# Routing each image to its experts during the attention of the next one

## The edit

The routing of the first mixture becomes a class whose steps attention's engine programs call. In the turn of image i, TensorE centers the eight tiles of image i-1 in three groups (3, 3 and 2 tiles) through the one bank `gram_ps`, and later makes the prefix sums; ScalarE and VectorE do their steps between those of attention, and GpSimd scatters. Image 7 is routed after attention, with three banks. The loops over images are unrolled in Python. `rep` holds three groups of four heads instead of four groups, as a ring in the memory that the experts' weights take afterwards; they are loaded once the last convolution is done. The zeroing of the routed buffer (`rows0`) is issued at once at the first convolution of image 0, that of the other two buffers over the later images.

```diff
+REPS = 3
+CUTS = (0, 3, 6, TPI)
...
+class Router:
...
+    def center(self, pe, b, g, X, bank):
+        n = 3 * b + g
+        if n == 0:
+            pe.wait_ge(self.ready, 4)
+        if g > 0:
+            pe.wait_ge(self.summed, b * TPI + CUTS[g])
+            pe.wait_ge(self.taken, 2 * n)
+        for k, t in enumerate(range(CUTS[g], CUTS[g + 1])):
+            last = pe.matmul(bank[:, k * (C + E0):(k + 1) * (C + E0)], X[:, (b * TPI + t) * P:(b * TPI + t + 1) * P], self.rhs[:, :], start=True, stop=True)
+        last.then_inc(self.centered, 1)
+    def prefix(self, pe, b, bank):
+        pe.wait_ge(self.summed, (b + 1) * TPI)
+        pe.wait_ge(self.taken, 6 * (b + 1))
+        pe.wait_ge(self.chosen, 2 * b + 1)
+        E, places = E0, TPI * E0
+        for t in range(TPI):
+            pe.matmul(bank[:, (t + 1) * E:places + E].rearrange("p (t e) -> p t e", e=E), self.ones_b[:, :],
+                      self.both[:, t, None, :].broadcast_to([P, TPI - t, E]), start=(t == 0), stop=False)
+        pe.matmul(bank[:, E:places], self.upper_b[:, :], self.both[:, 1:, :].rearrange("p t e -> p (t e)"), start=False, stop=False)
+        pe.matmul(bank[:, 0:E], self.upper_b[:, :], self.both[:, 0, :], start=False, stop=True).then_inc(self.prefixed, 1)
...
+    def deviation(self, act, b, g, bank):
+        n = 3 * b + g
+        act.wait_ge(self.centered, n + 1)
+        if g == 0 and b > 0:
+            act.wait_ge(self.dev_ready, b)
+        for k, t in enumerate(range(CUTS[g], CUTS[g + 1])):
+            if b * TPI + t > 1:
+                act.wait_ge(self.summed, b * TPI + t - 1)
+            act.activation(self.squares[:, t % 2, :], bank[:, k * (C + E0):k * (C + E0) + C], ACT.Square,
+                           accum_out=self.ssq[:, t:t + 1]).then_inc(self.summed, 1)
+        if g == 2:
+            act.wait_ge(self.summed, (b + 1) * TPI)
+            act.activation(self.sdev[:, :], self.ssq[:, :], ACT.Sqrt, bias=self.eps[:, 0:1], scale=1.0 / C).then_inc(self.dev_ready, 1)
+    def scale_rows(self, act, b):
+        act.wait_ge(self.chosen, 2 * b + 2)
+        act.activation(self.expo[:, :, 0], self.expo[:, :, 1], ACT.Exp).then_inc(self.expd, 1)
+        for k in range(TPI):
+            row = self.xt[:, b % 2, k, 0:C]
+            act.activation(row, row, ACT.Copy, scale=self.rstd[:, k:k + 1]).then_inc(self.normed, 1)
...
+    def link(self, dve, ins):
+        self.n_steps += 1
+        ins.then_inc(self.step, 1)
+        dve.wait_ge(self.step, self.n_steps)
...
+    def take(self, dve, b, g, bank):
+        n, t0, t1 = 3 * b + g, CUTS[g], CUTS[g + 1]
+        dve.wait_ge(self.centered, n + 1)
+        dve.wait_ge(self.summed, b * TPI + t1)
+        if b >= 2 and g == 0:
+            dve.wait_ge(self.sent_again[b % 2], 16 * TPI * (b // 2))
+        tiles = bank[:, 0:(t1 - t0) * (C + E0)].rearrange("p (k c) -> p k c", c=C + E0)
+        dve.tensor_copy(self.xt[:, b % 2, t0:t1, 0:C], tiles[:, :, 0:C]).then_inc(self.taken, 1)
+        dve.tensor_copy(self.raw[:, t0:t1, :], tiles[:, :, C:]).then_inc(self.taken, 1)
+    def choose1(self, dve, b):
+        tiles = [P, TPI, E0]
+        dve.wait_ge(self.dev_ready, b + 1)
+        if b:
+            dve.wait_ge(self.normed, TPI * b)
+        self.link(dve, dve.reciprocal(self.rstd[:, :], self.sdev[:, :]))
...
+    def choose2(self, dve, b):
+        for k in range(TPI):
+            last = dve.max_index(self.best_i[:, k, :], self.best[:, k, :], self.logits[:, k, :])
+        self.link(dve, last)
+        self.link(dve, dve.tensor_copy(self.choice[:, :, :], self.best_i[:, :, 0:TOP]))
...
+    def choose3(self, dve, b):
+        tiles = [P, TPI, E0]
+        if b == 0:
+            dve.wait_ge(self.ready, 4)
+        if b:
+            dve.wait_ge(self.prefixed, b)
+        for j in range(TOP):
+            self.link(dve, dve.tensor_tensor(self.hot[:, j], self.number[:, None, :].broadcast_to(tiles), self.choice[:, :, j:j + 1].broadcast_to(tiles), ALU.is_equal))
+        dve.tensor_tensor(self.both[:, :, :], self.hot[:, 0], self.hot[:, 1], ALU.add).then_inc(self.chosen, 1)
+        dve.tensor_tensor(self.expo[:, :, 1], self.best[:, :, 1], self.best[:, :, 0], ALU.subtract).then_inc(self.chosen, 1)
...
+    def weigh(self, dve, b):
+        t = slice(b * TPI, (b + 1) * TPI)
+        dve.wait_ge(self.expd, b + 1)
...
+    def assign1(self, dve, b, bank):
+        link, count, blocks, fresh, end, used = self.link, self.count, self.blocks, self.fresh, self.end, self.used
+        places = TPI * E0
+        dve.wait_ge(self.prefixed, b + 1)
+        link(dve, dve.tensor_tensor(self.place[:, :, :], bank[:, 0:places].rearrange("p (t e) -> p t e", e=E0), self.per_tile(count[:, b]), ALU.add))
+        dve.tensor_tensor(count[:, b + 1], count[:, b], bank[:, places:places + E0], ALU.add).then_inc(self.placed, 1)
+        dve.wait_ge(self.placed, b + 1)
+        link(dve, dve.tensor_scalar(self.blocks_i[:, :], count[:, b + 1], float(P - 1), None, ALU.add))
...
+    def assign4(self, dve, b):
+        for j in range(TOP):
+            self.link(dve, dve.tensor_tensor(self.picked[:, :, :], self.place[:, :, :], self.hot[:, j], ALU.mult))
+            self.link(dve, dve.tensor_reduce(self.slot_f[:, j], self.picked[:, :, :], AX.X, ALU.add))
+        dve.tensor_copy(self.slot[:, b % 2], self.slot_f[:, :, :]).then_inc(self.slots_ready, 1)
+    def second(self, dve, b):
+        dve.wait_ge(self.sent[b % 2], 16 * TPI * (b // 2 + 1))
+        flag = self.xt[:, b % 2, :, C]
+        dve.tensor_scalar(flag, flag, -1.0, None, ALU.add).then_inc(self.dest_ready, 1)
...
+    def dispatch(self, pool, b, j):
+        if j == 0:
+            pool.wait_ge(self.slots_ready, b + 1)
+            pool.wait_ge(self.normed, TPI * (b + 1))
+        else:
+            pool.wait_ge(self.dest_ready, b + 1)
+        done = (self.sent if j == 0 else self.sent_again)[b % 2]
+        for t in range(TPI):
+            pool.indirect_dma_start(self.rows, bass.IndirectOffsetOnAxis(ap=self.slot[:, b % 2, j, t:t + 1], axis=0), self.xt[:, b % 2, t, :], None,
+                                    bounds_check=self.rows.shape[0] - 1, oob_is_err=False).then_inc(done, 16)
...
-        rep = sb("rep", [NDX * HD3, HEADS, PADLEN])
+        rep = big[0:NDX * HD3, 0:REPS * 4 * PADLEN].rearrange("p (g h n) -> p g h n", g=REPS, h=4)
...
                 def copies(b):
                     for hg in range(HG):
                         pad_ready.wait(sp, b, 4 + hg + 1)
+                        group = HG * b + hg
+                        if group >= REPS:
+                            conv_done.wait(sp, (group - REPS) // HG, 4 * ((group - REPS) % HG + 1))
                         for h in range(4):
                             for dx in range(NDX):
-                                sp.dma_start(rep[HD3 * dx:HD3 * (dx + 1), 4 * hg + h, :],
+                                sp.dma_start(rep[HD3 * dx:HD3 * (dx + 1), group % REPS, h, :],
                                              pad[SLOT * h + BASE[hg]:SLOT * h + BASE[hg] + HD3, hg, dx:dx + PADLEN]).then_inc(rep_in[hg].sem, 16)
-                with sp.Fori(0, B) as i:
-                    copies(i)
+                for b in range(B):
+                    copies(b)
+                conv_done.wait(sp, B - 1, 16)
+                for to, of in gated_loads(d, w12, w3):
+                    sp.dma_start(to, of).then_inc(w_in, 16)
+                sp.wait_ge(w_in, N_LOADS + 48)
             @block.gpsimd
             def _(pool):
                 pool.memset(pad[:, 0:2, :], 0.0).then_inc(zeroed, 1)
-                parts = clearing(d["zeros"], *scratch) if scratch else []
+                router.number_tokens(pool)
+                first, later = clearing(d["zeros"], scratch[0]), clearing(d["zeros"], *scratch[1:])
+                conv_done.wait(pool, 0, 1)
+                for to, of in first:
+                    pool.dma_start(to, of).then_inc(cleared, 16)
+                pool.wait_ge(cleared, 16 * len(first))
                 for b in range(B):
-                    conv_done.wait(pool, b, 1)
-                    for to, of in parts[b::B]:
-                        pool.dma_start(to, of).then_inc(cleared, 16)
-                pool.wait_ge(cleared, 16 * len(parts))
+                    if b < B - 1:
+                        conv_done.wait(pool, b + 1, 1)
+                        for to, of in later[b::B - 1]:
+                            pool.dma_start(to, of).then_inc(cleared, 16)
+                    router.dispatch(pool, b, 0)
+                    router.dispatch(pool, b, 1)
+                pool.wait_ge(cleared, 16 * (len(first) + len(later)))
+                router.all_sent(pool)
             @block.vector
             def _(dve):
...
                         divide(i - 1, 2, 1, False)
                         add(i - 1, 2, 0)
                     masks(i, 0)
-                    for u in range(16):
-                        conv(i, odd, u)
-                        if u == 1:
```

(166 more changed lines are left out.)

105 lines of the change are left out of this document (added).

## The program it belongs to

```python
# x: (8, 128, 32, 32), f32. ln_c, ln_t: (v - mean) / sqrt(var + eps) over the 128 channels
x = x + linear_attention(ln_c(x))        # qkv, 3x3 and 5x5 depthwise + grouped 1x1 branches, relu attention, projection
t = to_tokens(x)                         # 8 images x 1024 tokens x 128
t = t + moe0(ln_t(t))                    # 16 experts, the two best
x = from_tokens(t)
x = x + deformable_conv(ln_c(x))
t = t + moe1(ln_t(t))                    # 8 experts, the best one, limited capacity

def moe0(x):
    logits = einsum('bsd,de->bse', x, gate_w) + gate_b
    top_probs, top_idx = top_k(softmax(logits), 2)
    top_probs = top_probs / sum(top_probs)
    dispatch = sum(one_hot(top_idx, 16) * top_probs[..., None], axis=-2)
    hidden = silu(einsum('bsd,edh->bseh', x, w1)) * einsum('bsd,edh->bseh', x, w2)
    return einsum('bseo,bse->bso', einsum('bseh,eho->bseo', hidden, w3), dispatch)
```

## Baseline

| | |
|---|---|
| median of three runs | 2222.38 us |
| profiled execution, its own time | 2226.81 us |
| its span | 2225.0 us |
| mean granted TensorE clock | 0.884 |
| TensorE busy | 1684.8 us (76%) |
| VectorE busy | 1077.9 us (48%) |
| ScalarE busy | 736.7 us (33%) |
| GpSimd busy | 451.6 us (20%) |
| attention's last addition to X | starts at 901.93 us, 0.69 us long |
| loads of the routing stage | issued from 902.90 us; TensorE starts at 907.73 us |

### One profiled run, no edit

How to read it: one execution, slowest core, us unless ns; L and a number is a source line. 1 busy time by engine, 2 the same in 40 slices (tenths; PEclk the granted TensorE clock), 3 DMA queues, 4 the chain that set the end, 5 groups by cost and what they waited for, 6 DMA issues and landing times. The chain is left out here.

```text
span 2225.0 us, 45689 instructions
## 1 busy us (share of the span) xinstructions
PE 1684.8 (76%) x16564; PEld 897.4 (40%) x16565; DVE 1077.9 (48%) x2182; ACT 736.7 (33%) x1727; POOL 451.6 (20%) x459
## 2 busy tenths in 40 slices
PE   4999999999899999420189986575498995168853
PEld 2243434343434343220056654452355554134422
DVE  3454545453636363775044332640898855511118
ACT  2030303031212111441033332532587776423323
POOL 0000000000000000177545555300000003724432
PEclk8999999999999999655599999587799997589985
DMA  5643526261717170311122221522101100122213
GB/s 153 168 105 112 143 73 158 59 170 43 189 33 188 42 190 4 130 53 52 56 62 72 75 68 37 165 77 61 40 23 41 42 23 25 38 71 80 57 53 132
DMA packets 115352, 186.99 MB, mean 84 GB/s; under 512 B 21768, under 2 KB 86428, under 8 KB 112114
## 3 DMA queue, kind: packets, MB, share of 16 engines
q1 hardware_dynamic: 98896, 139.82, 24.9%
q0 software_dynamic: 15696, 43.50, 5.6%
q10 hardware_dynamic: 594, 1.24, 0.2%
HBM read 74.29 MB, written 55.93 MB: 59 GB/s over the span
## 5 line engine op out<-in xcount | busy, mean ns | idle before, releaser
L440 PE MATMUL attention_ps_a<-attention_rep,attention_tap 120*32 120x512 f32 x4096 | 448.9, 595 | 14.2 <-DMA attention_rep<-attention_pad 8.7
L440 PEld LDWEIGHTS attention_ps_a<-attention_rep,attention_tap 120*32 120x32 f32 x4096 | 146.9, 109 | 306.8 <-issue 289.5
L231 DVE TENSOR_SCALAR attention_att<-attention_ps_a,attention_consts 128x512 f32<-128x512 f32 x128 | 103.4, 808 | 239.5 <-PE attention_ps_a L440 239.5
L878 POOL DMA_INDIRECT rows<-r_xt,r_slot x192 | 187.4, 976 | 107.4 <-issue 56.4
L254 DVE RECIPROCAL attention_rs<-attention_sq 128x512 f32<-128x512 f32 x48 | 160.7, 3348 | 53.9 <-ACT attention_sq L356 53.1
L1113 POOL DMA_INDIRECT results<-gated_y,gated_dest x144 | 140.1, 973 | 153.3 <-ACT gated_y L1054 113.9
L191 POOL DMA_DIRECT2D rows<-in_zeros x13 | 6.9, 537 | 796.4 <-PE attention_ps_a L440 796.4
L1642 ACT ACTIVATE sample_spread<-sample_dist,sample_own 128x1024 f32<-128x1024 f32 x128 | 140.4, 1156 | 40.4 <-DVE sample_dist L1586 40.2
L991 PE MATMUL gated_ps_x<-moe_w,gated_xT 128*128 x296 | 141.5, 601 | 10.0 <-issue 7.8
L1691 PE MATMUL sample_ps_s<-sample_spread,sample_dist 64*32 64x64 f32 (+1 forms) x6144 | 118.9, 248 | 37.5 <-DVE sample_spread L1598 25.3
L1691 PEld LDWEIGHTS sample_ps_s<-sample_spread,sample_dist 64*32 64x32 f32 (+1 forms) x6144 | 104.3, 109 | 83.3 <-issue 82.8
(11 more groups left out here) (224 smaller groups left out, 2660.8 us busy)
## 6 DMA issues: line engine op xcount, KB each, us to landing
attention_rep<-attention_pad SPq DMA_DIRECT2D x640, 114.8 KB
rows<-in_zeros POOLq DMA_DIRECT2D x12, 1225.5 KB, 7.6
gated_xin<-rows SPq DMA_DIRECT2D x38, 258.0 KB, 2.9
k_yin<-results SPq DMA_DIRECT2D x16, 512.0 KB, 4.8
sample_image<-xrows SPq DMA_DIRECT2D x32, 256.0 KB, 4.5
moe_w<-in_moe_w SPq DMA_DIRECT2D x3, 2048.0 KB, 15.2
limited_xin_e<-rows SPq DMA_DIRECT2D x9, 645.0 KB, 4.5
X<-in_x SPq DMA_DIRECT2D x8, 512.0 KB, 11.6
```

Source lines behind the costliest of these rows:

```text
L231: dve.tensor_scalar(att[:, slot_of(odd, s), hg, j * HALF:(j + 1) * HALF], cv[j][:, :], bias[:, s, hg:hg + 1], floor[:, hg:hg + 1], ALU.add ...
L440: last = pe.matmul(rows16(cv[j][SLOT * h:SLOT * (h + 1), :]), taps[s - 1][:, 4 * hg + h, dy, :], src[:, :, 0:W], start=(dy == 0), stop=(dy ...
L878: pool.indirect_dma_start(rows, bass.IndirectOffsetOnAxis(ap=slot[:, j, t:t + 1], axis=0), xt[:, t, :], None, bounds_check=n_rows - 1, oob ...
```

## Forecast, written ahead of the run

Attention was taken as bound by TensorE, the routing behind it by GpSimd's 128 scatters; hiding seven of eight images' routing gains 148 us, less 17 of matmuls and 11 of waits: -120 us, so 2102 us, range 2082 to 2132.

## On the chip

Run time went down by 4.7%.

The changed kernel took 2118.94 us, the median of four runs (2114.15 to 2119.16), against 2221.64 us of the kernel before beside it (2220.09 to 2226.37): a ratio of 0.9529, 95% interval 0.9509 to 0.9549. It is 102.7 us faster by the medians; the two profiled executions, 2226.81 and 2118.85 us, lie 108.0 us apart, and their spans too.

A forecast was written before the change was run, and what follows sets the result against it.

The forecast's parts named there:

- the two terms for what attention pays: Attention, seven images: about 17 us of added matmuls on TensorE, and 11 us for steps that TensorE waits for.
- a tail of 47 us: Behind attention's end, last image's routing: some 22 us to the first scatter, then two lots of 8 scatters, each landing.
- the two sets: Last image's scatters behind attention: 8 (10 us), 2.3 us to land, 8 more (10 us), 2.3 us to land.
- 17 us of matmuls and 11 us of waits in seven turns: Attention: routing matmuls at full clock take half their old time, about 17 us; TensorE waits 1.5 us an image, 11.
- the ring costs nothing but in image 0, where the burst of clearing may delay copies: Attention's ring of three groups: no cost except image 0, where clearing may delay copies; no time given.
- The strongest way to the other side: Attention: queues, VectorE's chains and narrow ring stop TensorE over 18 us an image, giving about 2235 us; slower 0.02.

## Review

### Why the prediction was right, and which of its steps missed

The forecast was 2102 us with a range of 2082 to 2132 and a chance of 0.97 of faster; the median is 2118.94 us against 2221.64 us. Direction and range held, and the gain was 102.7 us instead of 120. The mechanism and the size of the tail held; the two terms for what attention pays were both mis-sized and cancelled by luck, and two costs were not in the sum.

**The main cause.** The old routing stage was bound by GpSimd, which issued 128 scatters about 1.28 us apart while TensorE worked 38 of 140 us. GpSimd's idle time ahead of these scatters was (us, times):

```profile
  issue: 38.1, 125
  DVE r_slot L827: 28.7, 2
```

That is 0.3 us between one scatter and the next, without a wait, and two waits for slots, 25.0 us of them ahead of the first scatter. So once the scatters began, little but GpSimd itself set their pace. 112 of them now lie under attention, and from attention's end to the last scatter are 46.1 us instead of 192.7: 146.6 us off the path. With the routing of all images put back behind attention, and everything else of the change kept, the kernel took 2269.8 us, 151 us more than the changed kernel; about 27 us of the 151 are that version's own slower order (219.5 us for what the old stage did in 192.7).

**The step "a tail of 47 us".** Right within 2 us: with the landing the trace has 48.4. The forecast had 22 us to the first scatter (its own terms, 25.6 less 5, give 20.6) and 25 for the two sets; the trace has 23.9 us (940.2 to 964.1) and 22.2 us to the end of the last issue, and the landing of some 2.3 us. The experts' first matmul came 9.6 instead of 7.4 us after the last scatter, 2.2 us that were not forecast. They lie ahead of the experts' first load, which was issued 6.8 us after the last scatter's end where it had been 4.6; why is open.

**The step "17 us of matmuls and 11 us of waits in seven turns".** The sum came out by luck, as its parts did not: the matmuls were 7.5 us too small and the waits some 8 too large. A turn is 110.0 us with the routing in it, 106.6 us with it behind attention, and 106.2 us in the kernel before with its loops unrolled: 3.9 us a turn, 27 us for seven. 3.4 of them are routing. TensorE's matmuls of it are 3.5 us a turn, so 24.5 us and not 17: the forecast halved the old stage's durations as if all of them had been at half the clock, but their mean was a mix, and a centering record went only from 423 to 304 ns (from 447 to 286 by the medians at a granted clock of 0.50 and 1.00, so a doubled clock doesn't halve it either; why is open). And TensorE hardly waits for VectorE's chains: it is idle 5.0 us of a turn with them (105.0 of 110.0 busy) and 4.9 without (101.6 of 106.5). What remains beyond the matmuls is about 0.4 us a turn for the projection that was moved forward: putting it behind a first unit of convolution gave a turn of 109.6 us. The 1.5 us of waiting that the trace shows there mostly stand in for another wait, of up to 0.9 us a turn, which the kernel before had. VectorE's chains of 12 us an image (64.6 us busy in a turn against 52.7 without them; forecast 13) are free.

**The step "the ring costs nothing but in image 0, where the burst of clearing may delay copies".** It named the mechanism and gave it no time in the sum. The burst cost 9 to 10 us. From the end of the first convolutions (65.9 us; before 58.6) to image 1's first centering the changed kernel took 34.9 us against 29.6, and the next turn was 3.6 us longer than those behind it (113.6 against 110.0 us): 8.9 us. With the eight transfers put behind later convolutions of image 0, the ring's waits kept, the two stretches were 26.9 and 112.9 us, 8.7 less, and the kernel took 2108.9 us, 10.1 less by the medians. Another 2.1 us of image 0's lengthening fall ahead of the burst, which is issued at 63.7 us, so they have another cause, which is open. The ring itself cost nothing that the trace shows: SyncE issues image 0's copies without an idle gap, and TensorE's three waits for copies in the whole of attention are all in the first 107 us. In the 10 us in which TensorE worked 3.6 the DMA engines moved 418 GB/s at a share of 1.02. The Trainium skill, in DMA: Bandwidth & Descriptors, section Specifications, puts the ceiling of the fabric between the DMA engines and SBUF at 435 GB/s; the 418 lie just below it, but the clearing goes from HBM to HBM, so no run here shows that this ceiling was the limit. The same page, section Queues, rings and completion order, says that each DMA engine takes its queues in turn, a packet at a time; no run here shows the order of the packets, but the copies did go on beside the burst, more slowly: image 0's 80 were issued in 77.2 us, and in 65.7 us with the clearing later.

**What was left out of the sum.** Attention's first matmul waits for one semaphore that counts all loads, and the change put six more behind it: it started at 19.0 instead of 13.9 us. With the six counted on a semaphore of their own it started at 14.1 us. By the profiled executions the gain is 108.0 us against the forecast's 120: 5.2 us at the start and 11.0 in and behind image 0 (8.9 of them the burst's) were not in the sum, the tail with what follows it gave 144.4 instead of 148, and 6.6 and 1.2 us came back, since the rest of attention grew by 21.4 instead of 28 us and the rest of the kernel was that much shorter. The 6.6 are no cheaper routing, which costs 27 us: two turns of the kernel before were together 6.3 us longer than the others in this execution. And a stretch of one execution is not known to the microsecond: the rest of the kernel, which no version changes, took 1121.1 us here and 1124.8 us with the clearing later.

**The strongest way to the other side**, over 18 us of stops in each image, did not come near: 3.9 us a turn, matmuls included. (Its 2235 us need 18 us eight times, or 20.6 us in the seven turns that carry routing.) That the scatters themselves might be what slows attention is refuted as well: with those of seven images left out, the turn is still 110.0 us. The Trainium skill, in SBUF — State Buffer, section SBUF: two separate sides, tells that GpSimd can't write the descriptors of its DMAs while some VectorE operations run; here an issue takes 972 ns amid attention and 974 in the old stage, so nothing of it is seen.

**What stays open.** The two profiled executions lie 108.0 us apart and the medians 102.7, as the profiled one of the kernel before (2226.81 us) was 5.2 us above the median beside the changed kernel; its medians beside the later versions were 2224.21 and 2226.34 us. In that execution two turns are 3 us longer where its loops come round, and unrolling that kernel removes them from the trace (attention ends at 897.1 instead of 902.6 us), but its run times fell by only 1.1 us, within the interval (0.9984 to 1.0006). So unrolling is worth at most 3.6 of the 102.7 us by that interval, and whether it is worth anything is open.

### What to carry to other kernels

A stage that is bound by an engine which the stage before hardly uses can be laid under that stage. The price is then mostly the work that it adds to the engine that binds there: here 3.5 us of matmuls in each of seven images, for 146.6 us off the path, while scatters and long chains of small operations went in free. Look then at what the move drags to other places: loads that now stand ahead of the first matmul, and a preparation that must be done earlier and so becomes a burst. Spread such transfers over times at which nobody waits for a copy, and give loads that are needed late a semaphore of their own.

### What the runs showed that was not expected

- A wait in the trace is not its price: 1.5 us before the moved projection were worth 0.5 us a turn, as another wait of up to 0.9 us stood behind them.
- A wait for a transfer can cost more than itself: in the 10 us around the end of the 6.4 us of waiting the granted clock was 0.66, and the 128 matmuls behind it took 15.37 instead of 13.96 us.
- Doubling the granted clock did not halve the matmuls of 128x144: the median record took 447 ns in the tail at 0.50 and 286 ns in attention at 1.00. The old stage's mean of 423 ns held records of both levels.
- Unrolling the kernel before takes 3 us off each of two turns in the trace, and 1.1 us, with an interval of 0.9984 to 1.0006, off the run times.
